# A transformer block's second stage: coefficients summed by a third transfer, eight transposes instead of sixteen, and a new order of work

## The diff under test

- A third accumulating transfer (`add_halves`) adds the second half of the coefficients to the first in SBUF; TensorE then transposes 8 blocks instead of 16 (the last tile keeps 16). The transposes go to the PSUM banks of the up product instead of those of the gate product. `coef` has two buffers.
- The pair sums of two heads are one VectorE instruction; the exponentials have two buffers instead of four; the separate negation of the best scores is gone.
- Transposed features use a bank of the expert product's PSUM.
- The three loops have a new order. In iteration `t`, VectorE and ScalarE now treat tile `t + 1`.

```diff
...
         def experts(pe, c):
+            pe.wait_ge(q["lo_ready"], min((c + 1) // 2, NP - 1) + 1)
+            if c:
+                pe.wait_ge(q["silu_ready"], c)
+            by_feature(pe, ps_e, down_hi, down_lo, c).then_inc(q["e_ps"], 1)
+
+        def ups_product(pe, c):
             pe.wait_ge(q["hi_ready"], c // 2 + 1)
             pe.wait_ge(q["lo_ready"], c // 2 + 1)
             if c:
-                pe.wait_ge(q["silu_ready"], c)
-            by_feature(pe, ps_e, down_hi, down_lo, c).then_inc(q["e_ps"], 1)
-
-        def ups_product(pe, c):
-            if c:
                 pe.wait_ge(q["up_ready"], c)
+            if c >= 4:
+                pe.wait_ge(q["wT_ready"], c - 3)
             by_feature(pe, ps_u, wu_hi, wu_lo, c).then_inc(q["up_ps"], 1)
 
         def gates_product(pe, c):
             if c:
                 pe.wait_ge(q["gate_ready"], c)
-            if c >= 3:
-                pe.wait_ge(q["wT_ready"], c - 2)
             by_feature(pe, ps_g, wg_hi, wg_lo, c).then_inc(q["gate_ps"], 1)
+
+        def hfT_bank(p):
+
+            return ps_e[:, 0, :] if p else ps_m
...
+                def add_halves(t):
+
+                    pool.wait_ge(q["low_done"], 16 * (t + 1))
+                    pool.wait_ge(q["high_done"], 16 * (t + 1))
+                    pool.dma_start(coef[:, t % 2, 0, :], coef[:, t % 2, 1, :],
+                                   accum_op=ALU.add).then_inc(q["full_done"], 16)
 
...
                 def log_sum_exp(t):
 
-                    dve.wait_ge(q["negm_ready"], t + 1)
                     dve.wait_ge(q["log_ready"], t + 1)
-                    dve.tensor_tensor(neg_lse[:, :], neg_m[:, :], log_z[:, :], ALU.subtract).then_inc(q["lse_ready"], 1)
-
-                def pair_sums(t, n):
-
-                    if t and n == 1:
-                        dve.wait_ge(q["low_done"], 16 * t)
-                    if t and n == 3:
-                        dve.wait_ge(q["high_done"], 16 * t)
-                    dve.tensor_tensor(pair[:, n, :, :],
-                                      sims[:, t % 2, 0, n, 0:XR].unsqueeze(2).to_broadcast([128, XR, NK]),
-                                      sims[:, t % 2, 1, n, :].unsqueeze(1).to_broadcast([128, XR, NK]),
+                    dve.scalar_tensor_tensor(neg_lse[:, :], log_z[:, :], -1.0, best[:, :, 0],
+                                             ALU.mult, ALU.subtract).then_inc(q["lse_ready"], 1)
+
+                def pair_sums(t, half):
+
+                    heads = slice(2 * half, 2 * half + 2)
+                    if t:
+                        dve.wait_ge(q["high_done" if half else "low_done"], 16 * t)
+                    dve.tensor_tensor(pair[:, heads, :, :],
+                                      sims[:, t % 2, 0, heads, 0:XR].unsqueeze(3).to_broadcast([128, 2, XR, NK]),
+                                      sims[:, t % 2, 1, heads, :].unsqueeze(2).to_broadcast([128, 2, XR, NK]),
                                       ALU.add).then_inc(q["pair_ready"], 1)
...
+                stats(dve, 4)
+                aggregate_f(dve, 4)
+                mlp(0)
+                split_hid(0)
+                split_hfT(dve, 1)
                 for t in range(-1, NB + 1):
-                    now, c = 0 <= t < NB, t + 2
-                    if now:
-                        top_keys(dve, t)
-                        top_pairs(dve, t)
-                        best_pairs(dve, t)
-                        relative(dve, t)
-                    if c - 1 < 2 * NP:
-                        mlp(c - 1)
-                    if now:
-                        pair_sums(t, 0)
-                        pair_sums(t, 1)
-                        head_sums(t)
-                        pair_sums(t, 2)
-                        log_sum_exp(t)
-                        pair_sums(t, 3)
+                    c = t + 2
                     if t >= 1:
                         weights(t - 1)
-                    if c - 1 < 2 * NP:
-                        split_hid(c - 1)
-                    if now:
-                        pick(t, 0)
-                        pick(t, 1)
-                    if t + 5 < NB:
-                        stats(dve, t + 5)
-                    if now:
-                        pick(t, 2)
-                        pick(t, 3)
-                        rest_of(t)
-                    if t + 5 < NB:
-                        aggregate_f(dve, t + 5)
+                    if c < 2 * NP:
+                        mlp(c)
+                    if t + 1 < NB:
+                        top_keys(dve, t + 1)
+                        top_pairs(dve, t + 1)
+                        best_pairs(dve, t + 1)
+                        relative(dve, t + 1)
+                    if c < 2 * NP:
+                        split_hid(c)
+                    if t + 1 < NB:
+                        pair_sums(t + 1, 0)
+                        head_sums(t + 1)
                     if t >= 1:
                         result(t - 1)
-                    if t % 2 and (t + 3) // 2 < NP:
-                        split_hfT(dve, (t + 3) // 2)
-                    if t == NB - 1:
-                        add_last(t, 0)
-                        add_last(t, 1)
+                    if t + 1 < NB:
+                        log_sum_exp(t + 1)
+                        pair_sums(t + 1, 1)
+                        for n in range(PH):
+                            pick(t + 1, n)
+                        rest_of(t + 1)
+                    if t % 2 == 0 and (t + 4) // 2 < NP:
+                        split_hfT(dve, (t + 4) // 2)
+                    if t + 6 < NB:
+                        stats(dve, t + 6)
+                        aggregate_f(dve, t + 6)
+                    if t + 1 == NB - 1:
+                        add_last(t + 1, 0)
+                        add_last(t + 1, 1)
...
                 def shares(t, n):
 
                     act.wait_ge(q["lse_ready"], t + 1)
-                    act.wait_ge(q["pair_ready"], PH * t + n + 1)
-                    act.activation(epair[:, n, :, :], pair[:, n, :, :], ACT.Exp,
+                    act.wait_ge(q["pair_ready"], 2 * t + n // 2 + 1)
+                    if PH * t + n >= 2:
+                        act.wait_ge(q["picked_ready"], PH * t + n - 1)
+                    act.activation(epair[:, n % 2, :, :], pair[:, n, :, :], ACT.Exp,
                                    bias=neg_lse[:, n:n + 1]).then_inc(q["epair_ready"], 1)
 
+                act.preload_act_table_set("silu_and_others")
                 expert_silu(0)
+                norm_f(act, 2)
+                norm_f(act, 3)
                 ups(0)
-                for t in range(-1, NB):
-                    now, c = t >= 0, t + 2
-                    if t % 2 == 0 and t // 2 + 1 < NP:
-                        round_hfT(act, t // 2 + 1)
-                    if c - 1 < 2 * NP:
-                        gates(c - 1)
-                        if now:
-                            expert_silu(c - 1)
-                    if t == -1:
-                        norm_f(act, 2)
-                        norm_f(act, 3)
-                    if 4 <= t + 4 < NB:
-                        norm_f(act, t + 4)
-                    if now:
-                        act.preload_act_table_set("natural_log_exp_and_others")
-                        exp_best(t)
-                    if c - 1 < 2 * NP:
-                        round_hid(c - 1)
-                    if now:
-                        log_sums(t)
-                        for n in range(PH):
-                            shares(t, n)
-                        if c - 1 < 2 * NP - 1:
-                            act.preload_act_table_set("silu_and_others")
+                gates(0)
+                ups(1)
+                round_hfT(act, 1)
+                round_hid(0)
+                for t in range(-1, NB - 1):
+                    c = t + 2
                     if c < 2 * NP:
-                        ups(c)
-                    if 1 <= t + 1 < NB:
+                        gates(c)
+                    if t >= 0:
                         copy_sims(act, t + 1)
+                    if c < 2 * NP:
+                        expert_silu(c)
+                    if t + 5 < NB:
+                        norm_f(act, t + 5)
+                    act.preload_act_table_set("natural_log_exp_and_others")
+                    exp_best(t + 1)
+                    if c < 2 * NP:
+                        round_hid(c)
+                    log_sums(t + 1)
+                    shares(t + 1, 0)
+                    shares(t + 1, 1)
+                    if c + 1 < 2 * NP:
+                        ups(c + 1)
+                    if t % 2 == 0 and (t + 4) // 2 < NP:
+                        round_hfT(act, (t + 4) // 2)
+                    shares(t + 1, 2)
+                    shares(t + 1, 3)
+                    if c + 1 < 2 * NP:
+                        act.preload_act_table_set("silu_and_others")
...
                 def transpose_coef(t):
 
-                    if t + 2 < 2 * NP:
```

(104 more changed lines are left out.)

## The computation

```python
def ffn(hidden, Wg, bg, Wu, bu, Wd, bd, Wq, keys, down_embed, up_embed):   # hidden: layernorm(h)
    q = (hidden @ Wq).reshape(b, t, 2, H, RET // 2)              # H = 4 heads
    sim = einsum('btphn,hkpn->pbthk', q, keys)                   # 2 x 64 keys
    sc, ix = top_k(sim, 8)
    all_sc = sc[0][..., :, None] + sc[1][..., None, :]           # 8 x 8 pairs
    scores, pk = top_k(all_sc, 8)                                # idx: the expert of each pair
    w = einsum('btd,bthkd->bthk', hidden, down_embed[idx])
    w = silu(w) * softmax(scores)
    experts = einsum('bthk,bthkd->btd', w, up_embed[idx])
    mlp = silu(hidden @ Wg + bg) * (hidden @ Wu + bu) @ Wd + bd
    return mlp + experts                                         # added to h
```

## Where the time went without the edit

| | us |
|---|---|
| median of 3 runs (lowest to highest) | 661.64 (661.11 to 662.29) |
| the profiled execution's own time | 662.02 |
| its span in the trace | 660.2 |
| TensorE (PE) busy in the span | 624.2 |
| VectorE (DVE) busy | 555.0 |
| ScalarE (ACT) busy | 386.7 |
| GpSimd (POOL) busy | 232.7 |

### Its profile

One profiled execution on the slowest core, in us unless ns is written; L12 is line 12 of the kernel. 1 busy time (PEld: TensorE's weight loads), 2 busy tenths in 40 slices (PEclk: granted clock), 3 DMA queues, 4 the chain that ended last, 5 costly groups with the idle time before them and its releaser, 6 DMA issues.

```text
span 660.2 us, 16531 instructions
## 1 busy us (share of the span) xinstructions
PE 624.2 (95%) x6320; PEld 565.5 (86%) x6320; DVE 555.0 (84%) x1157; ACT 386.7 (59%) x697; POOL 232.7 (35%) x431
## 2 busy tenths in 40 slices
PE   4799999999999999796999999999999999999977
PEld 3678888888888887686989999999999999999975
DVE  4476878888888888754999999999999999999994
ACT  2226353536353536527877777777777777777640
POOL 1155757565656566720222112122222221101110
PEclk9779999999999999898899999999999999999989
DMA  8472222121212111003333333444444433333430
GB/s 255 111 303 76 68 61 88 52 94 51 95 49 97 49 55 40 14 10 123 65 70 76 72 69 71 86 88 89 89 88 88 89 69 64 62 64 66 81 79 13
DMA packets 25683, 53.30 MB, mean 81 GB/s; under 512 B 3782, under 2 KB 14320, under 8 KB 24928
## 3 DMA queue, kind: packets, MB, share of 16 engines
q1 hardware_dynamic: 19744, 33.56, 15.9%
q0 software_dynamic: 5184, 18.88, 15.7%
q10 hardware_dynamic: 704, 0.19, 0.2%
HBM read 28.87 MB, written 4.85 MB: 51 GB/s over the span
## 4 chain that ended last, share of the span: by engine, by line
PE 51%; ACT 2%; DVE 1%; issue 1%; DVEq 0%; ACTq 0%
PE ps_o L1457 10%; PE ps_s L217 5%; PE ps_s L218 5%; PE ps_s L216 5%; PE ps_s L1446 5%; PE ps_yl L216 3%; PE ps_yl L218 3%; PE ps_yl L217 3%; PE ps_o L1431 3%; PE ps_o L1433 3%; PE ps_o L1432 3%; PE ps_x L259 1%; PE ps_x L260 1%; PE ps_x L261 1%; PE ps_x L248 1%
## 5 line engine op out<-in xcount | busy, mean ns | idle before, releaser
L1188 POOL DMA_DIRECT2D coef<-pair x36 | 31.8, 882 | 254.1 <-DVE pair L1252 214.3
L604 POOL TENSOR_TENSOR diag<-nident,mx 112x448 bf16<-112x448 f32 x88 | 85.0, 988 | 32.6 <-DVE mx L698 32.6
L1388 ACT ACTIVATE epair<-pair,neg_lse 128x1024 f32<-128x1024 f32 x76 | 81.2, 1141 | 17.8 <-DVE neg_lse L1231 17.8
L1239 DVE TENSOR_TENSOR pair<-sims 128x1024 f32<-128x1024 f32 x76 | 91.3, 1224 | 0.0
L1457 PE MATMUL ps_o<-up,wT 128*128 128x256 f32 x304 | 71.5, 390 | 5.0 <-DVE wT L1283 5.0
L865 ACT ACTIVATE kT<-ps_x,bk 128x112 f32<-128x112 f32 x44 | 13.2, 350 | 102.8 <-PE ps_x L1010 102.8
L1457 PEld LDWEIGHTS ps_o<-up,wT 128*128 128x128 f32 x304 | 59.4, 196 | 14.6 <-DVE wT L1283 5.5
L1341 ACT ACTIVATE gate<-ps_s,bg 128x256 f32<-128x256 f32 (+1 forms) x80 | 30.5, 469 | 53.6 <-PE ps_s L218 53.6
L698 DVE TENSOR_REDUCE mx<-ps_s 112x4 f32<-112x448 f32 x88 | 49.9, 610 | 3.3 <-PE ps_s L963 2.6
L216 PE MATMUL ps_yl<-hfT_hi,down_lo 128*128 128x256 f32 (+1 forms) x160 | 47.1, 294 | 5.4 <-ACT silu L1352 5.4
L1252 DVE SCALAR_TENSOR_TENSOR pair<-pair,best,epair 128x1024 f32<-128x1024 f32 x38 | 48.6, 1279 | 0.0
(11 more groups left out here) (153 smaller groups left out, 1946.5 us busy)
## 6 DMA issues: line engine op xcount, KB each, us to landing
coef<-pair POOLq DMA_DIRECT2D x36, 512.0 KB, 5.0
xT<-in_xT SPq DMA_DIRECT2D x22, 336.0 KB, 4.4
xin<-in_x SPq DMA_DIRECT2D x22, 336.0 KB, 4.7
hx<-h_dram SPq DMA_DIRECT2D x19, 128.0 KB, 3.8
hr<-h_dram SPq DMA_DIRECT2D x19, 128.0 KB, 3.4
h_dram<-h SPq DMA_DIRECT2D x21, 111.0 KB
out<-hr SPq DMA_DIRECT2D x18, 128.0 KB, 1.9
down<-in_down SPq DMA_DIRECT2D x1, 1024.0 KB, 7.7
```

The costliest lines, as they stand in the source:

```text
L604: pool.tensor_tensor(diag[0:C, heads, :], nident[:, :].unsqueeze(1).to_broadcast([C, HB, C]), mx[:, heads].unsqueeze(2).to_broadcast([C, H ...
L1239: dve.tensor_tensor(pair[:, n, :, :], sims[:, t % 2, 0, n, 0:XR].unsqueeze(2).to_broadcast([128, XR, NK]), sims[:, t % 2, 1, n, :].unsquee ...
L1388: act.activation(epair[:, n, :, :], pair[:, n, :, :], ACT.Exp, bias=neg_lse[:, n:n + 1]).then_inc(q["epair_ready"], 1)
```

## A guess before measuring

The bound was to move from TensorE (18.04 us per tile) to the VectorE-ScalarE loop (18.6 us): about +9 us over 16 tiles, +6 us at the end, 1 us back, so +14 us, near 675 us; 8 in 10 between 655 and 686.

## Measured

The kernel now needs 7.1% more time.

The changed kernel takes 709.09 us (707.88 to 710.6, 4 runs) against 661.96 us before on the same chip: 1.0715 times as long, 95% interval 1.0688 to 1.0741. The profiled execution's span is 707.9 us instead of 660.2 us, 47.7 us more.

The account below looks back on a forecast made before the run.

Parts of the forecast that it names:

- the wait for the high part: Second-stage loop: VectorE, after the relative scores, stands for ScalarE's exponentials and high part, 0.23 + 1.05 us, giving 18.2 us per tile.
- TensorE, with less work, was said to wait: Second-stage loop: TensorE needs about 17.2 us per tile and waits, as the bound moves to VectorE and ScalarE.
- A tile was put at 18.6 us: Second-stage loop: 18.6 us per tile instead of 18.04, over 16 tiles about +9 us.
- The third of the four picks: VectorE's pick 2: ScalarE's up activations, and rounding in every second tile, come between shares 1 and 2; some 0.4 us.
- The third transfer: Transfer of the coefficients in the loop: lies behind a whole tile of slack and should cost no time.
- Eight transposes less: TensorE's coefficient transposes: eight of sixteen go, so TensorE needs about 17.2 us per tile; 0.83 us less.
- The end: After the loop: last-but-one tile's weights come behind the last picks, so out product, last MLP product and transposes queue; about +6 us.
- The start: Before the loop: the earlier table load gives back 1 us.

## Review

### Why the prediction was wrong

The forecast was 675 us, slower by the new order; measured were 709.09 us. The direction and the place of the new wait were right. Its size was not, nor the part that TensorE has in it, nor the sign of the start.

**Main cause.** VectorE takes the low part of the hidden tile (`hid_lo`) directly behind the relative scores (`rel`), where ScalarE's high part (`hid_hi`) cannot be ready. With this one call moved behind the pair sums, the changed kernel took 663.05 instead of 709.09 us; with the call moved to the early place in the kernel before, that took 701.74 instead of 661.14 us.

- *The step that failed: the wait for the high part was put at 0.23 + 1.05 = 1.28 us per tile.* It measured 28.9 us in the 13 tiles between 340 and 610 us, 2.2 us. The sum took only the two activations behind the relative scores and let ScalarE stand ready for them. In the trace, in a tile in the middle, ScalarE reaches the exponentials 1.0 us after the scores are done, because silu waits for the expert product, and a normalization and a table load of 1.28 us follow.
- *TensorE, with less work, was said to wait.* It did, but that wait was no slack. The result of a tile (`hr`) stands behind the wait on VectorE, the next MLP product behind the result, the expert product behind the MLP product, and silu behind that. With the result alone moved ahead of the wait, the changed kernel took 700.24 us, 8.9 us less.
- *A tile was put at 18.6 us, and 16 tiles at +9 us.* The 18 steps from one tile's scores to the next took 19.74 us each, +36.1 us against the same steps before. Of these 27.1 us too little, the longer tile is (19.74 - 18.6) x 18 = 20.5; the rest is that the steps before average 17.73 us, not the 18.04 us of the middle, and that there are 18. Of the longer tile, 2.2 - 1.28 = 0.9 us is the wait of the first point. The sum also had no wait of VectorE for the transposed coefficients; it measured 4.7 us in the 13 tiles, 0.4 us each, and comes from TensorE's lower clock (last section).
- *The third of the four picks was to wait 0.4 us per tile.* About right: the picks waited 4.4 us for their exponentials in these 13 tiles, 0.3 us each.
- *The third transfer was to cost nothing.* The runs agree: without it and with sixteen transposes the changed kernel took 717.28 us, more and not less, and a transfer issued at 455.87 us, with 4.6 us from issue to landing in the median, was read only at 468.17 us. The transfer alone was not tried.
- *Eight transposes less take 0.83 us from TensorE's tile.* Right, once the waits are away: with the low part moved, TensorE is busy in all of the stretch from 405 to 426 us, and a tile in the middle takes 17.27 instead of 18.04 us.
- *The end was to cost 6 us.* From the last relative scores on it cost 7.3 us. The weights of the last tile but one (`wT`) start 14.7 us after the last relative scores instead of 6.9 us, and from there to the end it is 20.7 us instead of 21.2. No run isolated this; it was read from the two timelines:

```profile
632.12 0.18 DVE L350 TENSOR_TENSOR rel<-best 128x32 f32<-128x32 f32 x1
...
639.05 1.21 DVE L1283 TENSOR_TENSOR wT<-silu,ps_s 128x1024 f32<-128x1024 f32 x1
```

of the kernel before, and of the changed kernel:

```profile
672.50 0.19 DVE L355 TENSOR_TENSOR rel<-best 128x32 f32<-128x32 f32 x1
...
687.16 1.22 DVE L1296 TENSOR_TENSOR wT<-silu,ps_s 128x1024 f32<-128x1024 f32 x1
```

- *The start was to give back 1 us.* It cost 4.3 us. In the changed kernel the second product of gates and ups stands ahead of the first tile's scores on VectorE, and the first low part waits 3.30 us for its high part. Neither was tried alone; with only the loop's low part moved, the first scores still start at 317.64 us.

So the gain of the saved transposes was there: with the low part moved, the loop is 6.9 us shorter than before (312.34 instead of 319.23 us over the 18 steps of the profiled execution), but start and end give back 11.6 us.

### What to carry to other kernels

When an order of work changes, ask of each pair of neighbours in an engine's sequence whether the second needs something that another engine can begin only after the first; such a pair costs the whole detour, including what stands in the other engine's queue. The other engine's arrival at that point has to be looked up, not only the length of its instructions. Follow what stands behind the waiting instruction through the other engines until it comes back or ends: where it comes back, idle time of an engine with little work is no slack.

### What the runs showed of the hardware

TensorE's granted clock fell after some of its new waits and not after others. Here are windows of the changed kernel before and behind the starts of three MLP products (columns: length; busy us and instructions of TensorE, its weight loads, VectorE, ScalarE and GpSimd; granted clock; DMA share; GB/s). The first had waited 1.79 us for the result of the tile before, the second 1.35 us and the third 1.79 us:

```profile
437.00:442.00 5.00, 3.21 (x27) 3.02 (x26) 4.12 (x6) 1.18 (x3) 0.31 (x1) 1.00 0.55 105
442.00:445.00 3.00, 3.00 (x26) 3.00 (x27) 3.00 (x2) 3.00 (x5) 0.00 (x0) 1.00 0.31 84
...
452.00:461.00 9.00, 7.66 (x52) 7.03 (x52) 6.72 (x21) 4.18 (x7) 2.12 (x3) 1.00 0.52 98
461.00:464.00 3.00, 3.00 (x25) 3.00 (x26) 3.00 (x2) 3.00 (x5) 0.00 (x0) 1.00 0.23 69
476.00:481.00 5.00, 3.21 (x27) 3.02 (x25) 4.02 (x6) 1.18 (x3) 0.90 (x1) 1.00 0.55 105
481.00:484.00 3.00, 3.00 (x15) 3.00 (x16) 3.00 (x2) 3.00 (x5) 0.00 (x0) 0.55 0.26 70
```

In the first two cases the clock stays at 1.00, and the matmuls follow one another by 0.12 us. In the third it is 0.55 in the mean of three microseconds, and they start 0.21 us apart, here two of TensorE's timeline:

```profile
481.48 0.42 PE L1449 MATMUL ps_o<-wd_lo,hid_hi 128*128 128x256 f32 x1
481.70 0.42 PE L1450 MATMUL ps_o<-wd_hi,hid_hi 128*128 128x256 f32 x1
```

The first and the third case are alike in the wait and in TensorE's work of the 5 us before, 3.21 us, and differ all the same: these windows do not show what decides. The Trainium skill states in "TensorE: Matmul & The Clock Gate", section "Part 1: The HAM clock gate", that the clock has two levels, 1.2 and 2.4 GHz; the two spacings of the matmuls, 0.12 and 0.21 us, roughly agree, and 0.55 is a mean over both levels.

So a wait of TensorE can cost more than its own length. With the slow MLP product the transposes of the coefficients came later, and VectorE waited for them:

```profile
450.12 1.22 DVE L1296 TENSOR_TENSOR wT<-silu,ps_s 128x1024 f32<-128x1024 f32 x1
...
490.73 1.22 DVE L1296 TENSOR_TENSOR wT<-silu,ps_s 128x1024 f32<-128x1024 f32 x1 [1.54 <-PE ps_s L1466]
```

The tile whose relative scores start at 454.63 us began 18.99 us after the one before; the tile at 495.25 us, with the slow MLP product ahead of it, 20.51 us after the one before, 1.5 us more. Four of the 18 steps had such a product and took 20.47 to 20.52 us, so the clock accounts for at least about 6 us of the 36.1 us of the loop, an estimate from these steps. It is not the main cause: in the kernel before with only the low part taken early, which took 701.74 us, the granted clock was 1.00 in the mean from 340 to 610 us, and a step from one tile's scores to the next still took 19.92 instead of 17.73 us. With the low part of the changed kernel moved behind the pair sums, TensorE is busy throughout the stretch from 405 to 426 us, and the granted clock there is 1.00.
